# Two folds on GpSimd ahead of VectorE's sum over the masked rows, the sum one pair later, and a reordered opening of each batch

### What is the reference?

```python
def bi_wkv(r, k, v, w, u, time_emb):            # T = 512 steps, forward and reverse
    nf, df = scan(a * decay + ek * v), scan(b * decay + ek)        # ek = exp(min(k, 30))
    nb, db = the same, reverse=True
    num, den = nf + nb - ekv + euk * v, df + db - ek + euk
    return sigmoid(r) * (num / max(den, 1e-8)) * (0.8 + 0.2 * tf)

def L0_ffn(x):                                  # H = 512, I = 1408
    g, u = x @ w_gate.T, x @ w_up.T
    y = (silu(g) * u) @ w_down.T
    return y / sqrt(mean(y * y) + 1e-6)

def L1_ffn(x):
    xf = layernorm(x) * gamma + beta            # rows of 512 = 64 tiles x 8 columns
    tile_idx = best tile of sign(xf) @ signatures.T, within the best cluster
    x_slice = the 8 columns of xf that belong to tile_idx
    mn, mx = range of x_slice over all rows with that tile
    delta = spline((x_slice - mn) / (mx - mn)) * output_scale
    return x + delta placed in the 8 columns

x = x + L0_ffn(bi_wkv(x, side, side, ...))
x = x + L1_ffn(bi_wkv(x, side, side, ...))
```

### What was edited?

The masked rows are folded twice by GpSimd after pair 3 (512 columns to 256, 256 to 128, each value being a sum in which one term at most is not zero), and `gather` reduces the 128 that are left, one pair later, for the first three batches. Semaphore `slice_folded` is new. TensorE opens a batch with three of the four gate products of pair 0, then turns the signs, then makes three up products and the last of both. VectorE makes the forward scans of the new batch's first block in the fourth row, where the addition of beta came before, and the backward scans at pair 0; that addition moves behind the fourth row's gate. ScalarE takes the fourth row's squares where the third row had its predecessor's deviations, makes these deviations after the signs, the normalisation after the split of the base, and the tanh of pair 0 in the fourth row. GpSimd takes the fourth row's root first in the third row. The function `gate_tanh` of ScalarE is moved up unchanged.

```diff
@@ -26,7 +26,7 @@
 
 UNPACK = (2, 2, 1, 1, 1, 1, 1, 1, 1, 1, 0)
 
-GATHER_AT = 4
+GATHER_AT = 5
 
 IN_DRAM = (0, 1, 2, 3, 4, 5, 6, 7, 12, 13)
 CHUNKS = ((0, 2), (2, 4), (4, 8), (8, 12), (12, 16))
...
@@ -511,6 +511,8 @@
             def rows(t, first=True, second=True, cap=None, weigh=None):
 
                 c, c1 = t % TC, (t - 1) % TC
+                if first and c == TC - 2 and t < NCH - TC:
+                    y_root(t + 1)
                 if second:
                     g.wait_ge(s["variance_ready"], t)
                     g.tensor_tensor(stat[:, RSTD, c1:c1 + 1], stat[:, VAREPS, c1:c1 + 1], half[:, :], ALU.pow).then_inc(s["variance_root"], 1)
@@ -518,8 +520,6 @@
                     y_root(t)
                 if first and c >= 2 and t < NCH - TC:
                     residual(t)
-                    if c + 1 < TC:
-                        y_root(t + 1)
                 if second and t < NCH:
                     g.wait_ge(s["normalised"], t)
                     g.tensor_tensor(xf[:, c1, :], xf[:, c1, :], gam[:, :], ALU.mult).then_inc(s["gamma_applied"], 1)
@@ -539,6 +539,13 @@
                 rows = xf[:, lo:hi, :].rearrange("p c (t j) -> p (c t) j", j=SLICE)
                 g.tensor_tensor(rows, rows, onehot[:, TC * b + lo:TC * b + hi, :].rearrange("p c t -> p (c t)").unsqueeze(2)
                                 .broadcast_to([P, (hi - lo) * TILES, SLICE]), ALU.mult).then_inc(s["slice_selected"], 1)
+
+            def fold_slice(b):
+
+                for n in range(2):
+                    w = C >> n + 1
+                    g.wait_ge(*((s["slice_selected"], b + 1) if n == 0 else (s["slice_folded"], 2 * b + 1)))
+                    g.tensor_tensor(xf[:, :, 0:w], xf[:, :, 0:w], xf[:, :, w:2 * w], ALU.add).then_inc(s["slice_folded"], 1)
 
             def mix(b, i):
                 _, weigh, _, cap = mixing(b, i)
@@ -566,6 +573,8 @@
                         for i in unpack_with(j):
                             low_product(i)
                     mix(b, j)
+                    if b > 0 and j == SELECT_AT:
+                        fold_slice(b - 1)
                 for c in range(TC):
                     rows(TC * b + c, second=c > 0, cap=mixing(b, PAIRS + c)[3], weigh=mixing(b, PAIRS + c)[1])
 
@@ -714,6 +723,16 @@
                 a.wait_ge(s["y_squares_summed"], t + 1)
                 a.activation(stat[:, SSQEPS, c:c + 1], stat[:, SSQ, c:c + 1], ACT.Copy, scale=1.0 / C, bias=1e-6 / 64.0).then_inc(s["y_mean_square"], 1)
 
+            def gate_tanh(b, j):
+
+                e = PAIRS * b + j
+                a.wait_ge(s["gate_ready"], e + 1)
+                if j >= 2:
+                    a.wait_ge(s["hidden_low"], e - 1)
+                elif b > 0:
+                    a.wait_ge(s["hidden_low"], PAIRS * b)
+                a.activation(Tg[:, j % 2, :], ffn_bank(j, 0), ACT.Tanh, scale=2.0).then_inc(s["silu_tanh_ready"], 1)
+
             def rows(t, first=True, second=True, third=True, mixes=(None, None, None, None)):
 
                 b, c, c1 = t // TC, t % TC, (t - 1) % TC
@@ -739,7 +758,7 @@
                     if second:
                         normalise()
                 elif c == TC - 2:
-                    deviations(t - 1)
+                    y_squares(t + 1)
                 if first:
                     if mixes[3] is not None:
                         exponentials(shares[mixes[3]])
@@ -754,9 +773,9 @@
                         squares(mixes[2])
                     if not final and c == TC - 2:
                         signs(t - 2)
-                        normalise()
-                        y_squares(t + 1)
+                        deviations(t - 1)
                     elif not final and c == TC - 1:
+                        gate_tanh(b + 1, 0)
                         deviations(t - 1)
                         signs(t - 2)
                         normalise()
@@ -766,6 +785,7 @@
                         y_squares(t + 1)
                     if not final and c == TC - 2:
                         split_base(b + 1, splits(b, PAIRS + c))
+                        normalise()
                 if first and c + 1 < TC:
                     q1_row(t + 1)
 
...
                 mix(b, -1)
                 if b > 0:
                     copy_signs(TC * (b - 1))
-                gate_tanh(b, 0)
+                else:
+                    gate_tanh(b, 0)
                 for j in range(PAIRS):
                     e = PAIRS * b + j
                     if b > 0 and j < TC - 1:
@@ -956,13 +967,16 @@
 
                         pe.wait_ge(s["hidden_ready"], e)
                         pe.wait_ge(s["quotient_rows"], TC * b - 1)
+                        for m in range(CT - 1):
+                            pe.wait_ge(s["input_low"], CT * b + m + 1)
+                            product(0, 0, m)
+                        turn_signs(TC * (b - 1))
                         pe.wait_ge(s["mixed_ready"], TC * b - 1)
-                        for m in range(CT):
-                            pe.wait_ge(s["input_low"], CT * b + m + 1)
-                            for part in range(2):
-                                last = product(0, part, m)
-                                if m == CT - 1:
-                                    last.then_inc(s[("gate_ready", "up_ready")[part]], 1)
+                        for m in range(CT - 1):
+                            product(0, 1, m)
+                        pe.wait_ge(s["input_low"], CT * (b + 1))
+                        product(0, 0, CT - 1).then_inc(s["gate_ready"], 1)
+                        product(0, 1, CT - 1).then_inc(s["up_ready"], 1)
                     else:
                         for part in range(2):
                             if j >= 2:
@@ -1006,7 +1020,8 @@
                             turn_quotient(t + i)
                     if c == (1 if b == B - 1 else TC - 1):
                         turn_quotient(TC * b + TC - 1)
-                turn_signs(TC * b)
+                if b == B - 1:
+                    turn_signs(TC * b)
 
             for t in range(NCH - TC, NCH):
                 score(t)
@@ -1088,6 +1103,10 @@
                 nc.vector.tensor_scalar(E[:, :], kbuf[:, n % 2, :], 30.0, None, ALU.min).then_inc(s["side_capped"], 1)
 
             def scans(k):
+                forward(k)
+                backward(k)
+
+            def forward(k):
 
 
                 b, m, l = steps[k]
@@ -1101,6 +1120,11 @@
                         v.wait_ge(s["exp_value_ready"], shares[k] + 1)
                     nc.vector.tensor_tensor_scan(F[:, i, dst, :], d.broadcast_to([P, T]), src[:, :], 0.0,
                                                  ALU.mult, ALU.add).then_inc(s["forward_scanned"], 1)
+            def backward(k):
+
+                b, m, l = steps[k]
+                i = k % 2
+                d = decay_ps[:, (l * CT + m) * B + b:(l * CT + m) * B + b + 1]
                 v.wait_ge(s["forward_scanned"], 2 * k + 2)
                 nc.vector.tensor_scalar(edge_ps.unsqueeze(2), F[:, i, :, T - 1:T], turn[:, l, m, b:b + 1], None,
                                         ALU.mult).then_inc(s["edge_set"], 1)
@@ -1247,11 +1271,14 @@
                     nc.vector.tensor_tensor(xf[:, c2, :], xf[:, c2, :], bet[:, :], ALU.add).then_inc(s["beta_applied"], 1)
 
                 early = first and c >= 2 and t < NCH - TC
+                ahead = early and c == TC - 1
                 if early:
                     x1()
                 if start:
                     start()
-                if third:
+                if ahead:
+                    forward(mixing(t // TC + 1, 0)[0])
+                elif third:
                     shift()
                 add_own(w)
                 if first and not early:
@@ -1267,9 +1294,13 @@
                     nc.vector.scalar_tensor_tensor(xf[:, c, :], y_bank(t), 1.0, xf[:, c, :], ALU.add, ALU.mult,
                                                    accum_out=stat[:, SUM, c:c + 1]).then_inc(s["mixed_ready"], 1)
                     first_factor(r)
+                    if ahead:
+                        shift()
                 second_factor(r)
                 gate_input(r)
-                if scan is not None:
+                if scan is not None and not first and t % TC == 0:
+                    backward(scan)
+                elif scan is not None:
                     scans(scan)
 
             def split_base(b, ms):
@@ -1288,8 +1319,12 @@
 
             def gather(b, lo=0, hi=TC):
 
-                v.wait_ge(s["slice_selected"], b + 1 if lo == 0 else b + 2)
-                nc.vector.tensor_reduce(xs[:, TC * b + lo:TC * b + hi, :], xf[:, lo:hi, :].rearrange("p c (t j) -> p c j t", j=SLICE),
+                if b < B - 1:
+                    v.wait_ge(s["slice_folded"], 2 * b + 2)
+                else:
+                    v.wait_ge(s["slice_selected"], b + 1 if lo == 0 else b + 2)
+                left = C // 4 if b < B - 1 else C
```

(3 more changed lines are left out.)

### What does the profiler show before the change?

The page is one execution under the profiler, slowest core; times in us unless marked ns, Lnnn a source line. Parts: engine busy times, 40 slices in busy tenths (PEclk is TensorE's granted clock), DMA queues, the critical chain, the costliest instruction groups (busy, mean ns, idle before and its releaser), DMA issues.

```text
span 577.6 us, 6137 instructions
## 1 busy us (share of the span) xinstructions
PE 404.5 (70%) x1878; PEld 185.7 (32%) x1878; DVE 497.4 (86%) x712; ACT 327.7 (57%) x628; POOL 360.9 (62%) x299
## 2 busy tenths in 40 slices
PE   0001139687739969979498999794979989997810
PEld 0000014233314434424143444342434433444500
DVE  2989758899999968999999689999987799586797
ACT  3752724555546887545578774447787635457405
POOL 2384695877776765766587467557685755535246
PEclk9999999889869979989889799897999999998555
DMA  7500011000024020001000110000000100130004
GB/s 246 220 18 9 11 54 38 18 18 19 19 78 177 19 74 18 30 8 39 18 18 19 73 39 18 19 18 30 27 1 1 37 0 0 58 131 0 0 1 111
DMA packets 14512, 25.04 MB, mean 43 GB/s; under 512 B 3152, under 2 KB 3344, under 8 KB 14480
## 3 DMA queue, kind: packets, MB, share of 16 engines
q1 hardware_dynamic: 13040, 24.62, 12.1%
q0 software_dynamic: 1440, 0.04, 0.7%
HBM read 20.42 MB, written 4.24 MB: 43 GB/s over the span
## 4 chain that ended last, share of the span: by engine, by line
DVE 40%; PE 20%; issue 18%; ACT 9%; POOL 7%; POOLq 0%; DVEq 0%; ACTq 0%
DVE F L1102 9%; DVE G L1109 6%; PE ps L891 3%; PE ps L893 3%; DVE F L1118 3%; PE ps L892 3%; DVE G L1134 3%; DVE ps L1126 2%; PE ps L1000 2%; PE ps L1001 2%; PE ps L1002 2%; DVE Tg L1343 2%; DVE Tg L1347 2%; DVE xs L1292 2%; ACT Tg L825 2%
## 5 line engine op out<-in xcount | busy, mean ns | idle before, releaser
L891 PE MATMUL ps<-base_hi,wg_hi 128*128 128x512 f16 x352 | 141.0, 401 | 59.1 <-POOL base_lo L444 28.1
L892 PE MATMUL ps<-base_lo,wg_hi 128*128 128x512 f16 x352 | 140.6, 400 | 0.0
L893 PE MATMUL ps<-base_hi,wg_lo 128*128 128x512 f16 x352 | 140.1, 398 | 0.0
L561 POOL TENSOR_TENSOR h_lo<-Tg,h_hi 128x512 f16<-128x512 f32 x44 | 51.8, 1177 | 89.4 <-ACT h_hi L843 89.3
L1000 PE MATMUL ps<-wd_hi,h_hi 128*128 128x512 f16 x176 | 69.5, 395 | 24.5 <-POOL h_lo L561 15.4
L843 ACT ACTIVATE h_hi<-Tg 128x512 f16<-128x512 f32 x44 | 27.7, 628 | 97.4 <-DVE Tg L1347 97.4
L1109 DVE TENSOR_TENSOR_SCAN G<-ps,F 128x512 f32<-128x512 f32 x64 | 78.9, 1275 | 1.1
L891 PEld LDWEIGHTS ps<-base_hi,wg_hi 128*128 128x128 f16 x352 | 35.8, 102 | 110.1 <-POOL base_lo L444 30.8
L1001 PE MATMUL ps<-wd_lo,h_hi 128*128 128x512 bf16 x176 | 69.5, 395 | 0.0
L1002 PE MATMUL ps<-wd_hi,h_lo 128*128 128x512 f16 x176 | 69.1, 393 | 0.0
L428 POOL TENSOR_TENSOR ekv<-E,vs 128x512 f32<-128x512 f32 x32 | 41.3, 1290 | 38.3 <-ACT vs L616 18.3
(11 more groups left out here) (169 smaller groups left out, 883.2 us busy)
## 6 DMA issues: line engine op xcount, KB each, us to landing
kbuf<-in_kT SPq DMA_DIRECT2D x32, 256.0 KB, 3.0
xTb<-in_xT SPq DMA_DIRECT2D x4, 1024.0 KB, 5.1
z<-in_x SPq DMA_DIRECT2D x4, 1024.0 KB, 9.8
out<-z SPq DMA_DIRECT2D x16, 256.0 KB, 2.6
h_lo<-in_gu_pack SPq DMA_DIRECT2D x1, 704.0 KB, 6.5
xf<-in_gu_scale SPq DMA_DIRECT2D x1, 704.0 KB, 7.8
z<-in_dn_pack SPq DMA_DIRECT2D x1, 640.0 KB, 11.4
h_hi<-in_dn_scale SPq DMA_DIRECT2D x1, 640.0 KB, 11.9
```

The costliest lines, as they stand in the source:

```text
L561: g.tensor_tensor(h_lo[:, j, :], Tg[:, j % 2, :], h_hi[:, j, :], ALU.subtract).then_inc(s["hidden_low"], 1)
L891: nc.tensor.matmul(dst, wg_hi[:, m, cols], base_hi[:, m, :], start=(m == 0), stop=False)
L892: nc.tensor.matmul(dst, wg_hi[:, m, cols], base_lo[:, m, :], start=False, stop=False)
L893: return nc.tensor.matmul(dst, wg_lo[:, m, cols], base_hi[:, m, :], start=False, stop=(m == CT - 1))
```

### How fast was the old version?

| | before |
|---|---|
| median of 3 runs | 578.45 us (578.03 to 579.86) |
| profiled execution, its own time | 580.01 us |
| span in the profile | 577.6 us |
| mean granted TensorE clock | 0.902 of full speed |
| busy: PE, DVE, ACT, POOL | 404.5, 497.4, 327.7, 360.9 us |
| share of the span: PE, DVE, ACT, POOL | 70%, 86%, 57%, 62% |
| chain that ended last | DVE 40%, PE 20%, issue 18%, ACT 9%, POOL 7% |

### What happened to the run time?

Run time went up by 0.96%.

| | before | after |
|---|---|---|
| median of 4 runs | 578.97 us (578.03 to 579.86) | 584.68 us (583.35 to 585.38) |
| profiled span | 577.6 us | 582.2 us |
| busy DVE, POOL | 497.4, 360.9 us | 492.9, 372.0 us |

The changed kernel is slower: ratio 1.0096, 95% interval 1.0070 to 1.0122 (about 5.7 us), where 567 us was forecast. VectorE is busy for 4.5 us less, which is what the folds were for, and the kernel still takes longer.

The account below looks back on a forecast made before the run. VectorE was taken to set the pace of the second and third batch, gate and up matmuls to weigh most in the last. 2 x 2.3 + 2 x 3 + 2 = 12.6 us less, minus about 1 us for new waits: 567 us, range 560.5 to 573.5.

Parts of the forecast that it names:

- a smaller sum on VectorE: Second and third batch: VectorE's reduce over the masked rows falls from 3.87 to about 1.0 us.
- earlier openings of the batches: Batch openings: gate products ahead of the signs and scans filling waits win 3 us in each of two, 2 in the last.
- The second pair's gate hardly moves: At each opening: ScalarE's late copy of the turned signs leaves this gate almost unmoved and VectorE waiting; 3 us still counted.
- the copy now follows four more operations: ScalarE's queue at each opening: four more operations precede the copy of the turned signs; no separate time given.
- The early part of the opening: First product on VectorE at a batch's opening comes about 2 us sooner, with the scans out of its way.
- The folds: 2.3 us in each of two batches, and nearly nothing in the last: Net gain of VectorE's smaller reduce, with GpSimd folds of about 1.8 and 0.9 us ending some 0.8 us late.
- TensorE's 43% of the chain: Last batch: gate and up matmuls are 43% of its chain, so the smaller reduce is worth nearly nothing there.
- The other side: Reordered ScalarE and GpSimd queues delay second and third pair 5 us per batch, giving 582 us; slower had chance 0.05.

### Why was the prediction wrong?

It forecast a faster kernel by two gains: a smaller sum on VectorE, and earlier openings of the batches. The measured kernel is slower, 584.68 against 578.97 us. The main cause is in the reordered opening (pairs are counted from 0): TensorE's work of pair 0 moved forward, while ScalarE's copy of the turned signs, which TensorE scores before it makes pair 1's gate, stayed behind the rest of the fourth row and came later. TensorE idles 4.24 us for it in each of three openings and then runs pair 1's gate below its full clock; the tanh of that gate holds up the rest of ScalarE's queue, and VectorE waits for the last of it. With that single copy moved right behind pair 0's tanh, the kernel took 574.34 us, 0.9916 of the kernel before (0.9884 to 0.9948). With the folds taken out and the opening left as changed it took 589.28 us (1.0159); with the folds alone 573.75 us (0.9892). These ratios are to the kernel before as timed beside these runs, 579.57 us. So moving the copy stopped the loss, but the reordered opening still added nothing to the folds.

**"The second pair's gate hardly moves", and 3 us are won in each of two openings and 2 us in the last.** This is the step that failed. The openings cost 2.46, 1.67 and 4.04 us instead. The start of that gate (pair 1's) was mis-sized least: it came 0.83, 0.61 and 1.47 us later than the batch's lateness accounts for. In the third batch of the kernel before, the copy started at 325.59 us and TensorE's last product of pair 0 at 326.95 us, so the copy was hidden. Afterwards that product started at 325.00 us and the copy at 328.99 us: both ends of the handover moved, apart from each other. The prediction compared the copy with the gate, and never with the moment at which TensorE runs out of work. It also said that the copy now follows four more operations. The fourth row's deviations, signs, normalisation and mean preceded it before as well; new ahead of it were pair 0's tanh and a wait of 0.76 us for VectorE's addition of beta, on top of a batch that arrived 2.16 us late.

**The clock was left out, and it is the larger part.** Behind the idle 4.24 us, in pair 1's gate, the granted clock is 0.65 over 217.0 to 221.5 us, 0.72 over 330.5 to 334.5 us and 0.52 over 443.5 to 449.0 us, where the kernel before had 1.00 in the same gates. The slow stretch was there before, but one pair earlier: TensorE idled 3.83 us for the signs in the third batch, and pair 0's products then ran at 0.50 (319.3 to 324.5 us). The reordering freed pair 0 of it (1.00 after the change) and put it on the gate whose tanh ScalarE's queue waits for. From the gate's start to its tanh it took 4.47, 3.91 and 5.37 us instead of 2.8 us each time: 5.4 us of the 8.2 us that the openings cost. With the copy moved ahead, TensorE idled 0.80 and 1.42 us in two pieces in the third batch, the clock in the gate was 1.00, and the gate took 2.79 us again. The Trainium skill's page "TensorE: Matmul & The Clock Gate", section "What's actually happening", says that the clock is 1.2 GHz when idle and that activity releases it to 2.4 GHz; the trace agrees, as the matmuls start 0.43 us apart behind the idle stretch and 0.22 us apart later.

**What stood behind the late tanh was left out too.** The prediction followed pair 1's gate to VectorE's silu and stopped there. In the third batch pair 1's silu came 0.76 us later than before; the loss shows one pair on, with 3.84 us at pair 2's silu. ScalarE's queue has pair 0's fp16 copy, the rows and the own exponential (`euk` in the reference) behind that tanh, though none of them needs it. The own exponential ended at 339.9 instead of 335.8 us, and VectorE waited 2.89 us for it, 8.7 us in three openings. With the tanh moved behind the own exponential, TensorE idling as before for the late copy of the signs, the kernel took 578.02 us, no slower than before (0.9988, 0.9975 to 1.0001). So in the first two openings, which then cost -0.2 and 0.0 us, the queue is what passed the delay on. In the last, 2.5 of 4.04 us stayed: there TensorE has no idle time behind the late copy, and pair 3's silu waits 2.78 us for a tanh that waits for pair 3's gate. The Trainium skill, page "Perfetto Trace Analysis", section "Tensor Engine Instruction (MATMUL, LD_WEIGHTS)", calls the execution queues of ScalarE, VectorE and GpSimd strict FIFO; the trace agrees: the fp16 copy of pair 0 began at 334.91 us, right behind the tanh, though its input was ready at 328.6 us.

**The early part of the opening went as forecast.** Pair 0's silu came 1.76 and 2.29 us sooner in the second and third batch, where about 2 us were expected. It bought nothing: in the third batch VectorE then waited 1.75 us for GpSimd's product with gamma and 1.36 us for pair 1's tanh. The wait for gamma is new too, as ScalarE normalises the fourth row 3.4 us later (328.18 against 324.78 us); three such waits took 5.2 us.

**The folds: 2.3 us in each of two batches, and nearly nothing in the last.** They gave 0.99, 0.98 and 2.49 us, 4.5 us together, so the sum (4.6 us) was right by luck, through two errors that cancelled. In the second and third batch the reduce gave 2.8 us (3.87 to 1.08 us), but 1.35 us went back at once to a VectorE operation that stood still beside the fold (the cap of the side input, `min(k, 30)`: 1.77 instead of 0.42 us), and 0.38 us to a scan that now comes before GpSimd has its input, where the long reduce had covered that. The folds took 2.37 and 1.33 us, not 1.8 and 0.9: the prediction scaled them from the masking (3.68 us), whose second operand is bf16 and broadcast, rather than from GpSimd's fp32 operations on 512 elements, which take 1.27 us; which of the two differences matters was not tested. In the last batch the cap started at 471.60 us, when the first fold was all but over, and took 0.52 us, so most of the 2.8 us stayed (2.49 us).

The Trainium skill's page "SBUF — State Buffer", section "SBUF: two separate sides", says that VectorE in a two-port mode and GpSimd lock one pair of ports for a whole instruction and that the loser blocks; the trace agrees: the cap, started 0.89 us into the first fold of 2.37 us, ended 0.29 us behind it. The kernel before had it already, without any fold: in its third batch a cap beside GpSimd's product with gamma took 1.33 us and ended 0.29 us behind that.

In the last batch the forecast rested on TensorE's 43% of the chain from 440 to 500 us. That share is an average: at pair 4 the chain ran over VectorE's sum (466.4 to 470.2 us in the kernel before), and TensorE idled 1.50 us for the silu behind it. The same line had the sum in the chain with 6.3% of these 60 us, 3.8 us, which is the whole sum.

**The other side.** The sentence on how the time could end on the other side named the reordered queues of ScalarE and GpSimd, which would hold up the second and third pair, with 582 us. On ScalarE's side that is what happened, by a copy rather than by the squares that it named, and it was given a chance of 0.05. The fact that made it likely, a copy deep in ScalarE's queue that TensorE waits for, stood in the same text.

### What carries over to other kernels?

When work on one engine is moved ahead of a wait, list for each engine what its next instruction waits for then, and compare both ends of each handover with the trace before: a copy that was hidden by 1 us is exposed by moving its reader forward as much as by moving the copy back, and an idle TensorE may cost its clock on top of the gap, so ask which product the slow stretch will fall on. Then follow the queue behind a late instruction too, as the loss may show only at the last operation in it, one pair later. A share of the chain over a long stretch says nothing of a single place in it; read the chain at the place of the change. And scale a GpSimd operation only from one with the same types and the same kind of operands, and look at which VectorE operations will run beside it.

### What did the runs show of the hardware?

- A VectorE fp32 cap of 128x512 that takes 0.42 us alone took 1.77 us beside a GpSimd fold of 2.37 us, in the changed kernel and with the folds alone, and 1.33 us beside a GpSimd product of 1.27 us in the kernel before. VectorE operations that read PSUM kept their time beside the same two folds (silu 0.66 us; the own exponential times the value, line 1142, 0.74 us).
- Behind an idle stretch of 4.24 us TensorE ran at the lower clock in all three openings, and the price differed: 1.7, 1.1 and 2.6 us. In the kernel before it did so behind 3.83 us. Behind two idle pieces of 0.80 and 1.42 us it kept the full clock.
- GpSimd's fp32 add took 2.37 us for 1,024 and 1.33 us for 512 elements in a row.
